# Modulated projection and ±1-weight MLP: first loads on three queues, one projection half ahead of the variance, folds of 512 columns

**Profiler page.** One profiled execution on the slowest core, in us unless ns is written; L12 is line 12 of the kernel. 1 busy time (PEld: TensorE's weight loads), 2 busy tenths in 40 slices (PEclk: granted clock), 3 DMA queues, 4 the chain that ended last, 5 costly groups with the idle time before them and its releaser, 6 DMA issues.

```text
span 57.4 us, 674 instructions; the slowest of 8 cores (56.3 to 57.4 us)
## 1 busy us (share of the span) xinstructions
PE 52.7 (92%) x266; PEld 44.2 (77%) x266; DVE 20.0 (35%) x43; ACT 14.0 (24%) x26; POOL 14.3 (25%) x20
## 2 busy tenths in 40 slices
PE   4995799989999999999999999999999999999910
PEld 4992586968888888888888888888888888899900
DVE  0042346999999703104022040120401304051130
ACT  4522346156567104021040120401304003000000
POOL 1071000399999999400000000000000000000000
PEclk9999999999999999999999999999999999999999
DMA  0755999970000000000000000000000000003402
GB/s 0 181 99 100 330 186 273 373 276 14 0 11 0 0 0 0 0 0 0 0 0 0 0 0 0 0 0 0 0 0 11 0 0 0 0 0 112 149 14 91
DMA packets 2290, 3.18 MB, mean 55 GB/s; under 512 B 240, under 2 KB 1264, under 8 KB 2288
## 3 DMA queue, kind: packets, MB, share of 16 engines
q1 hardware_dynamic: 2288, 3.15, 19.5%
HBM read 2.63 MB, written 0.52 MB: 55 GB/s over the span
## 4 chain that ended last, share of the span: by engine, by line
PE 74%; DMA 11%; DVE 6%; SPq 4%; issue 1%
PE bank L356 74%; DMA k_sb<-in_k_dram 11%; DVE h_lo L260 3%; DVE wt L254 2%; DVE y_sb L291 1%; SPq L143 1%; SPq L142 1%; SPq L141 1%; SPq L140 1%; SPq L139 1%
## 5 line engine op out<-in xcount | busy, mean ns | idle before, releaser
L356 PE MATMUL bank<-h_hi,wt 128*128 128x512 f32 (+1 forms) x100 | 23.8, 373 | 0.3 <-DVE wt L254 0.3
L356 PE MATMUL bank<-h_lo,wt 128*128 128x512 f32 (+1 forms) x100 | 23.7, 372 | 0.0
L356 PEld LDWEIGHTS bank<-h_hi,wt 128*128 128x128 f32 x100 | 17.8, 188 | 3.7 <-DVE wt L254 0.5
L356 PEld LDWEIGHTS bank<-h_lo,wt 128*128 128x128 f32 x100 | 17.8, 188 | 3.3
L279 DVE SCALAR_TENSOR_TENSOR h_lo<-bank,h_hi 128x512 fp32r<-128x512 f32 x8 | 5.5, 692 | 23.3 <-ACT h_hi L215 23.3
L179 POOL TENSOR_SCALAR wt<-k_sb,twice_sign,minus_sign 128x1024 fp32r<-128x1024 uint8 x8 | 10.8, 1366 | 6.4 <-DMA k_sb<-in_k_dram 6.4
L215 ACT ACTIVATE h_hi<-bank 128x512 fp32r<-128x512 f32 x8 | 4.8, 598 | 24.2 <-PE bank L356 24.2
L212 ACT ACTIVATE h_hi<-bank 128x512 fp32r<-128x512 f32 x8 | 4.7, 599 | 3.9 <-PE bank L356 2.0
L275 DVE SCALAR_TENSOR_TENSOR h_lo<-bank,h_hi 128x512 fp32r<-128x512 f32 x8 | 4.9, 676 | 0.0
L254 DVE TENSOR_TENSOR wt<-k_sb 128x256 fp32r<-128x256 uint8 x8 | 4.3, 596 | 1.2 <-DMA k_sb<-in_k_dram 1.2
L304 PE MATMUL bank<-x_sb,w_mod 128*128 128x256 f32 x16 | 3.9, 386 | 0.2 <-DMA x_sb<-in_x_dram 0.2
(11 more groups left out here) (27 smaller groups left out, 11.4 us busy)
## 6 DMA issues: line engine op xcount, KB each, us to landing
k_sb<-in_k_dram SPq DMA_DIRECT2D x7, 256.0 KB, 7.0
x_sb<-in_x_dram SPq DMA_DIRECT2D x2, 128.0 KB, 3.4
x_sb<-in_x_dram SPq DMA_DIRECT2D x1, 256.0 KB, 5.0
out_dram<-y_sb SPq DMA_DIRECT2D x1, 256.0 KB, 2.2
out_dram<-y_sb SPq DMA_DIRECT2D x2, 128.0 KB, 1.8
small_sb<-in_w_dram SPq DMA_DIRECT2D x1, 131.5 KB, 2.1
small_sb<-in_w_dram SPq DMA_DIRECT2D x1, 128.0 KB, 3.8
```

What stands on the lines that cost most here:

```text
L356: mm = pe.matmul(sums, weights[kt], h[part][:, kt, a:z], start=(part == 0 and kt == 0), stop=(part == 1 and kt == kts - 1))
```

**Old kernel.**

- time: 59.62 us, median of 3 runs (58.74 to 60.46)
- profiled execution: 59.15 us, span of the slowest core 57.4 us (cores 56.3 to 57.4)
- busy share: PE 92%, weight load 77%, DVE 35%, ACT 24%, POOL 25%
- HBM: 2.63 MB read, 0.52 MB written
- projection matmul, 128x256 fp32 (L304): 16 records, 386 ns mean
- fold, 128x256 (L254): 8, 596 ns mean
- split of a projection, 128x256 (L260): 4, 476 ns mean
- small_sb half 0, from issue to landing: 131.5 KB, 2.1 us
- x of batch 1, from issue to landing: 256 KB, 5.0 us

**Reference program.**

```python
# x (16,256,256), cond (16,256), weight (256,256), k0 (512,1024), k1 (1024,1024), k2 (1024,256): bool
ys = cond * 256 ** -0.5
d = rsqrt(einsum('bi,io->bo', ys * ys, weight * weight) + 1e-8)      # "demod"
h = einsum('bsi,io->bso', x * ys[:, None, :], weight) * d[:, None, :]
dense = lambda k, h: h @ where(k, 1.0, -1.0)
h = s0 * dense(k0, concatenate([h, -h], -1))
h = s1 * dense(k1, relu(h) * 2)
h = s2 * dense(k2, relu(h) * 2)
out = x + h
```

**Modification.** The weights (with the conditions and scales) are one load on SyncE's queue, x of batch 0 and then all of k0 go through ScalarE's queue, and x of batch 1 through GpSimd's. k1 comes in two loads instead of four, right behind the weights. TensorE projects half m=0 of batch 0 first, then makes the whole variance (both tiles in one bank, one ScalarE root for both), then the rest of the projection. VectorE folds two tiles in one instruction; the first such fold stands ahead of the reciprocal of demod, the second between demod and the splits. The matmuls on a constant that TensorE runs until the weights are there are 30 instead of 22.

```diff
-WAKE = 22, 4
+WAKE = 30, 4
-K0_LOADS, K1_LOADS = 2, 4
+K1_LOADS = 2
         def var_bank(m):
-            return bank[KD * m][:, 0:WIDE]
+            return bank[0][:, m * WIDE:(m + 1) * WIDE]
+        var_sums = bank[0][:, 0:KD * WIDE].rearrange("p (m w) -> p m w", m=KD)[:, :, 0:B]
         def _(sp):
-            sp.dma_start(small_sb[:, 0:FIRST], w0).then_inc(w_in[0], 16)
-            sp.dma_start(x_sb[:, 0, 0], x00).then_inc(x0_in[0], 16)
-            sp.dma_start(small_sb[:, FIRST:SMALL], w1).then_inc(w_in[1], 16)
-            sp.dma_start(x_sb[:, 0, 1], x01).then_inc(x0_in[1], 16)
-            sp.dma_start(x_sb[:, 1], x1).then_inc(x1_in, 16)
-            n = KH // K0_LOADS
-            for i in range(K0_LOADS):
-                sp.dma_start(k0_sb[:, i * n:(i + 1) * n], k0[i]).then_inc(k0_in[i], 16)
+            sp.dma_start(small_sb[:], small).then_inc(w_in, 16)
             n = KH // K1_LOADS
             for i in range(K1_LOADS):
                 sp.dma_start(k1_sb[:, i * n:(i + 1) * n], k1[i]).then_inc(k1_in[i], 16)
...
         def _(pool):
+            pool.dma_start(x_sb[:, 1], x1).then_inc(x_in[1], 16)
             pool.memset(eps[:], EPS).then_inc(eps_made, 1)
-            pool.wait_ge(w_in[0], 16)
+            pool.wait_ge(w_in, 16)
...
         def _(act):
+            act.dma_start(x_sb[:, 0], x0).then_inc(x_in[0], 16)
+            act.dma_start(k0_sb[:], k0).then_inc(k0_in, 16)
             act.activation(root[:, 0:1], idle[:, 0:1], ACT.Sqrt).then_inc(root_table, 1)
+            act.wait_ge(w_in, 16)
             for kt in range(KD):
-                act.wait_ge(w_in[kt], 16)
                 act.activation(w2[:, kt], w(kt), ACT.Square).then_inc(w2_made, 1)
...
-            for m in range(KD):
-                act.wait_ge(var_summed, m + 1)
-                act.activation(of_tile(root, m), var_bank(m)[:, 0:B], ACT.Sqrt, bias=eps[:]).then_inc(root_made, 1)
+            act.wait_ge(var_summed, 1)
+            act.activation(by_tile(root), var_sums, ACT.Sqrt, bias=eps[:]).then_inc(root_made, 1)
...
         def _(dve):
-            dve.wait_ge(w_in[0], 16)
+            dve.wait_ge(w_in, 16)
...
             modulate(0, 0)
+            modulate(0, 1)
             modulate(1, 0)
-            dve.wait_ge(w_in[1], 16)
-            modulate(0, 1)
             modulate(1, 1)
-            dve.wait_ge(root_made, KD)
+            def fold(m):
+                dve.tensor_tensor(wt0[:, m:m + 2], k0_sb[:, m:m + 2, 0], k0_sb[:, m:m + 2, 1],
+                                  ALU.subtract).then_inc(wt0_made, 2)
+            dve.wait_ge(k0_in, 16)
+            fold(0)
+            dve.wait_ge(root_made, 1)
             dve.reciprocal(rough[:], root[:]).then_inc(demod_steps, 1)
...
-            def fold(m):
-                if m % (KH // K0_LOADS) == 0:
-                    dve.wait_ge(k0_in[m // (KH // K0_LOADS)], 16)
-                dve.tensor_tensor(wt0[:, m], k0_sb[:, m, 0], k0_sb[:, m, 1], ALU.subtract).then_inc(wt0_made, 1)
-            fold(0)
-            fold(1)
+            fold(2)
             dve.wait_ge(demod_made, 1)
             split_proj(0)
             split_proj(1)
-            for m in range(SPLIT_M, KH):
+            for m in range(4, KH, 2):
                 fold(m)
...
             pe.wait_ge(ys2_made, 1)
-            variance(0)
-            for kt in range(KD):
-                pe.wait_ge(x0_in[kt], 16)
-                pe.wait_ge(w_mod_made[0], kt + 1)
-                for m in range(KD):
-                    mm = project(0, m, kt)
...
-                if kt + 1 < KD:
-                    variance(kt + 1)
-            pe.wait_ge(x1_in, 16)
...
+            for b in range(B):
+                pe.wait_ge(x_in[b], 16)
                 for m in range(KD):
+                    for kt in range(KD):
+                        if m == 0:
+                            pe.wait_ge(w_mod_made[b], kt + 1)
+                        mm = project(b, m, kt)
+                    mm.then_inc(proj_done, 1)
+                    if b == 0 and m == 0:
+                        for kt in range(KD):
+                            variance(kt)
```

More of the change, by code:

```diff
@@ L25, with build @@
 BANKS = 8
-WAKE = 22, 4
+WAKE = 30, 4
 WIDE = P
 SPLIT_M = 2
-K0_LOADS, K1_LOADS = 2, 4
-COND, SCALES = D, D + KD * B
-FIRST = SCALES + 3
-SMALL = FIRST + (KD - 1) * D
+K1_LOADS = 2
+COND = KD * D
+SCALES = COND + KD * B
+SMALL = SCALES + 3
 PIECES = [(0, 0, ROWS), (1, 0, SEQ), (1, SEQ, ROWS)]
-def build(nc, w0, w1, x00, x01, x1, k0, k1, k2, out):
+def build(nc, small, x0, x1, k0, k1, k2, out):
     fp32, fp32r, u8, bf16 = mybir.dt.float32, mybir.dt.float32r, mybir.dt.uint8, mybir.dt.bfloat16
@@ L61, in w @@
         def w(kt):
-            a = FIRST + (kt - 1) * D if kt else 0
-            return small_sb[:, a:a + D]
+            return small_sb[:, kt * D:(kt + 1) * D]
         def cond(b, kt):
@@ L102, in var_bank, with by_tile @@
         def var_bank(m):
-            return bank[KD * m][:, 0:WIDE]
-        def of_tile(t, m):
-            return t[:, m * B:(m + 1) * B]
+            return bank[0][:, m * WIDE:(m + 1) * WIDE]
+        var_sums = bank[0][:, 0:KD * WIDE].rearrange("p (m w) -> p m w", m=KD)[:, :, 0:B]
+        def by_tile(t):
+            return t.rearrange("p (m b) -> p m b", m=KD)
         def cols(b):
@@ L113, in by_batch @@
             return t.rearrange("p (b s) -> p b s", b=B)
-        w_in, k2_in = [sem(f"w_in{kt}") for kt in range(KD)], sem("k2_in")
-        x0_in, x1_in = [sem(f"x0_in{kt}") for kt in range(KD)], sem("x1_in")
-        k0_in = [sem(f"k0_in{i}") for i in range(K0_LOADS)]
+        w_in, k2_in = sem("w_in"), sem("k2_in")
+        x_in = [sem(f"x_in{b}") for b in range(B)]
+        k0_in = sem("k0_in")
         k1_in = [sem(f"k1_in{i}") for i in range(K1_LOADS)]
@@ L228, in _ @@
             modulate(0, 0)
+            modulate(0, 1)
             modulate(1, 0)
-            dve.wait_ge(w_in[1], 16)
-            modulate(0, 1)
             modulate(1, 1)
-            dve.wait_ge(root_made, KD)
+            def fold(m):
[4 more added lines that the diff above has]
+            dve.wait_ge(root_made, 1)
             dve.reciprocal(rough[:], root[:]).then_inc(demod_steps, 1)
-            for m in range(KD):
-                dve.tensor_scalar(of_tile(var, m), var_bank(m)[:, 0:B], EPS, None, ALU.add).then_inc(var_made, 1)
+            dve.tensor_scalar(by_tile(var), var_sums, EPS, None, ALU.add).then_inc(var_made, 1)
             dve.wait_ge(demod_steps, 1)
-            dve.wait_ge(var_made, KD)
+            dve.wait_ge(var_made, 1)
             dve.wait_ge(gain_steps, 4)
@@ L297, in _ @@
                 pe.matmul(bank[1][:, 0:P], idle, idle, start=True, stop=True)
-            pe.wait_ge(w_in[0], 16)
+            pe.wait_ge(w_in, 16)
             for i in range(WAKE[1]):
@@ L312, in variance @@
                     mm = pe.matmul(var_bank(m), w2[:, kt, m * P:(m + 1) * P], ys2_wide,
-                                   start=(kt == 0), stop=(kt == KD - 1))
-                    if kt == KD - 1:
-                        mm.then_inc(var_summed, 1)
+                                   start=(kt == 0 and m == 0), stop=(kt == KD - 1), skip_group_check=True)
+                if kt == KD - 1:
+                    mm.then_inc(var_summed, 1)
             pe.wait_ge(ys2_made, 1)
-            variance(0)
-            for kt in range(KD):
-                pe.wait_ge(x0_in[kt], 16)
-                pe.wait_ge(w_mod_made[0], kt + 1)
+            for b in range(B):
+                pe.wait_ge(x_in[b], 16)
                 for m in range(KD):
-                    mm = project(0, m, kt)
-                    if kt == KD - 1:
-                        mm.then_inc(proj_done, 1)
-                if kt + 1 < KD:
-                    variance(kt + 1)
-            pe.wait_ge(x1_in, 16)
[L329 to L333, removed]
+                    for kt in range(KD):
[6 more added lines that the diff above has]
+                            variance(kt)
             for b in range(B):
@@ L396 @@
     scales = np.broadcast_to(scales, (P, 3))
-    k0 = np.asarray(L0_ffn_k0).reshape(2, KD, P, K0_LOADS, KH // K0_LOADS, P).transpose(3, 2, 4, 0, 1, 5)
+    k0 = np.asarray(L0_ffn_k0).reshape(2, KD, P, KH, P).transpose(2, 3, 0, 1, 4)
     k1 = np.asarray(L0_ffn_k1).reshape(KH, P, K1_LOADS, KH // K1_LOADS, P).transpose(2, 1, 3, 0, 4)
     k2 = np.asarray(L0_ffn_k2).reshape(KH, P, D).transpose(1, 0, 2)
-    cores = [{"w0": np.concatenate([weight[:, :D], conds[c], scales], axis=1), "w1": weight[:, D:],
-              "x00": xs[c, :, 0, 0], "x01": xs[c, :, 0, 1], "x1": xs[c, :, 1], "k0": k0, "k1": k1, "k2": k2}
+    cores = [{"small": np.concatenate([weight, conds[c], scales], axis=1),
+              "x0": xs[c, :, 0], "x1": xs[c, :, 1], "k0": k0, "k1": k1, "k2": k2}
              for c in range(CORES)]
```

**Effect.** The edit cost 11.2% of the run time.

The changed kernel takes 65.91 us (median of 4 runs, 65.58 to 66.99), the kernel before 59.68 us beside it: 1.112 times the time, 95% interval 1.091 to 1.133. That is 6.2 us slower.

What follows compares the result with a forecast made beforehand. Loads were taken to bound the head. k0 at 7.5 us, fold 0.8, demod 1.0, first h0 half 0.5, fold and four splits 2.3 start the 200 matmuls near 12.1 us, 0.4 earlier: 59.2 us, range 58.1 to 60.6.

Steps and rivals of the forecast that it cites:

- What bounds the kernel: Head of the kernel: loads bound it; TensorE's 200 matmuls stay at 42.23 us, and the time moves with their start.
- The weights at 4.0 to 5.2 us, both batches of x about then: Head loads on three queues: 771 KB at 200 to 300 GB/s from about 1.4 us, TensorE through the projection at 10.1.
- k0 at 7.5 us: Load of k0, which the first fold needs whole: estimated to land at 7.5 us, sharing the engines with k1; before, 9.11.
- Fold 0.8, demod 1.0 behind k0: Steps after k0 lands: the first fold takes 0.8 us, then demod 1.0; demod ended at 7.92 us before.
- The split phase, about 2 us instead of 2.75: First layer: with two folds ahead of it, its split phase takes about 2 us instead of 2.75.
- The way to the other side: Shared bandwidth lands k0 after 9.1 us; demod and splits wait, long stretch starts near 13.7, time 60.9; slower by over 2%: 0.22.

**Why the prediction was wrong.**

The prediction was 59.2 us, within 58.1 to 60.6; the kernel took 65.9. The main cause of the 6.2 us is that over the whole head loads on three queues did not get more bandwidth, they shared the same one, and so what is needed first no longer came first. With all loads put back on one queue, and nothing else changed, the kernel took 62.7 us in the median of four runs (61.1 in the quickest) beside 59.9 of the kernel before; with the first fold moved behind demod as well, 60.3 us beside 58.9.

**What bounds the kernel: right.** The 200 matmuls of the long stretch took 42.34 us after and 42.23 before, and the time moved by what their start moved: 12.1 to 18.4 us in the median core.

**The weights at 4.0 to 5.2 us, both batches of x about then: missed.** The step sized a landing by the bytes of the weights and x alone (771 KB), as if k0 and k1 waited their turn. Nothing made them wait. The weights came at 4.3 to 4.6 us on four cores and at 6.1 to 6.9 on the other four, median 5.4, no sooner than their second half before (5.3). x of batch 1, alone on GpSimd's queue, landed at 11.6 us in the median core, so TensorE was through the projection at 14.6 us, not at 10.1. The early rate did rise, from 111 to 127 GB/s over 1 to 5 us before to 138 to 242 after, but all loads whole on one queue moved 160 to 200 there, so that needed no three queues. The last load landed at 13.0 us in the median core with three queues and with one. The Trainium skill, "DMA: Bandwidth & Descriptors", section "Issuing engines are not separate DMA queues", says that DMAs started by different engines run on the same 16 DMA engines and interleave, and that starting them on several saves only the time to issue them. The traces agree, with those two landings.

**k0 at 7.5 us: the step that failed most.** The prediction said in words that k0 shares the engines with k1 and then priced it as if it came first: 771 KB and k0's 512 KB at 219 GB/s, the mean over 1 to 13 us on most cores, would land at 7.4 us (an estimate, from 1.4 us on), with nothing of k1's 1024 KB, all of it issued by 2.1 us. k0 took 11.3 us from its issue, beside k1 (11.4 in the median of its halves) and x of batch 1 (11.4), so k0's first fold started at 10.7 to 12.6 us (median 11.5, before 8.8). With k0 put ahead of k1 on SyncE's queue, the fold started at 7.0 to 8.8 us and the kernel took 62.8 us. It stayed above the kernel before. On the four cores where the weights came at 6.2 to 6.8 us, the long stretch started at 14.9 to 16.5; two of these waited for x of batch 1 until 12.1 us.

**Fold 0.8, demod 1.0 behind k0: right in kind, mis-sized.** Once k1 no longer stood behind k0, GpSimd began to expand it before VectorE had made demod, which the prediction didn't look at. The fold took 1.33 us instead of 0.69, and two steps on 4 elements took 0.85 and 0.90 us instead of 0.16. With these waits demod took 2.33 us from its reciprocal on, on the slowest core, where the sum had 1.0. With GpSimd held until demod was made, the three were back at 0.69 and 0.16, and the kernel took 63.2 us. So from the first fold to layer one 2.1 us of the median core's 4.1 were GpSimd's; in the kernel before the whole way took 0.6, as demod was done before k0 came. The Trainium skill, "SBUF — State Buffer", section "SBUF: two separate sides", says that VectorE and GpSimd share one pair of SBUF ports under an exclusive lock, held for a whole instruction, and that a VectorE operation with two SBUF inputs falls under it. The trace agrees: the three stretched operations read two tensors from SBUF, and the waits went when GpSimd was held. A fourth of that kind, the step between the two, still took 0.16 us.

**The split phase, about 2 us instead of 2.75: missed.** The first layer's batch-by-batch phase took 2.46 us in the median core, 2.47 before, so the gain that was to make the kernel faster did not come; on the slowest core it took 3.49, at a granted clock of 0.61.

**The way to the other side: named, and priced far too low.** k0 behind 9.1 us, with demod and the splits waiting, was given 60.9 us, 1.3 us over the kernel before, where 6.2 were measured, and the range ended below it. It had neither x of batch 1, nor GpSimd. With the fold behind demod and GpSimd held, late landing alone gave 63.5 us in the median of four runs and 62.8 in the two quicker ones: demod was ready and TensorE waited for x of batch 1, until 10.86 us on the slowest core. There the wait cost twice, as the projection behind it then took 3.67 us at a granted clock of 0.53, against 1.99 at 1.00 on another core.

**How the parts stand to each other.** They don't add, as each hides behind another. As ratios to the kernel before, timed beside each: 1.112 as changed, 1.064 with the fold moved alone, 1.065 with GpSimd held alone, 1.021 with one queue and the fold moved. In the kernel as changed, the median core's 6.3 us go: 2.7 for k0's later landing, 2.1 for GpSimd, 1.4 for demod behind the fold, 0.1 unassigned. The first two come from the queues: with one queue k0's fold started at 9.4 us instead of 11.5, and VectorE's three operations were back at 0.69 and 0.16 us on seven of the eight cores. The third does not: with one queue the way from the first fold to layer one still took 2.0 us in the median core, as it did with GpSimd held.

**Open.** With one queue and the fold moved, 60.3 us against 58.9 remain, a ratio of 1.021 (1.014 to 1.028). Which of the other parts that is, wasn't tried; the trace puts it on three cores, where TensorE took 3.8 us for the first projection half and the variance, 2.0 on another core, at a granted clock of 1.00 in both. Also open is whether GpSimd's queue is slow by itself: x of batch 1, alone on it, landed at 12.1 us on two cores even with k0 ahead of k1, and no run put it alone on another engine's queue.

**What to carry to other kernels.**

Where loads bound the head of a kernel, the order in which bytes land is the schedule; here three queues gave that order up and landed the last byte no sooner than one (13.0 us). Put the transfers in one queue in the order of need, or let a bulk load that is needed late stand behind the early ones, and price each landing with all the bytes that are in flight beside it. When a load comes earlier than it used to, ask which engine it wakes and whom that engine then makes wait.

**What the runs showed of the hardware.**

x of batch 1 was alone on GpSimd's queue with 256 KB, and landed no sooner than 768 KB on ScalarE's queue: 11.4 us from issue, against 11.3 for the last of those. With k0 moved to SyncE's queue it still took 7.4 to 10.9 us. That is far from an equal share between queues, and why isn't shown.

The clock of TensorE, 1.00 on all cores in the profiled run before, was lower on several cores after. On core 3 it was 0.61 in layer one's split phase, and 1.00 in that of core 4, both after some 2.0 us in which TensorE waited for h0 (core 3, then core 4; the columns are the stretch, its length, the busy time of TensorE's matmuls and weight loads, VectorE, ScalarE and GpSimd with their instructions, the granted clock, the DMA share and GB/s):

```profile
16.69:20.18 3.49, 3.49 (x17) 3.42 (x18) 3.41 (x7) 1.22 (x4) 3.49 (x3) 0.61 0.00 0
```

```profile
14.88:17.34 2.46, 2.46 (x17) 2.30 (x18) 2.44 (x6) 1.13 (x4) 2.46 (x3) 1.00 0.00 0
```

The same 16 matmuls took 3.49 us and 2.46. That 1.0 us fell on the slowest core. The same showed behind waits for x of batch 1 with the fold moved and GpSimd held: after 2.6 us of waiting the projection of that batch took 3.67 us at 0.53 on core 0, and after 2.2 us 1.99 at 1.00 on core 7. A granted clock of 1.00 is the upper of its two levels (2.4 GHz), and 0.53 is nearly all at the lower, half of that (1.2 GHz). Why one core lost its clock and the other didn't, the runs don't show.
